# Routing of a mixture of experts done batch by batch, with lists in DRAM, in place of one routing stage

### What does this kernel compute?

```python
# 8 batches of 256 rows of width 256
def L0_cond(x, label, Wi0, Wi1, Wo, sWi0, sWi1, sWo, g0, g1):
    ffn = lambda wi0, wi1, wo: (gelu(x @ wi0) * (x @ wi1)) @ wo
    share = ffn(sWi0, sWi1, sWo)
    expert = ffn(Wi0[label], Wi1[label], Wo[label])          # one expert of 5 per batch
    w = softmax(relu(concat(expert[:, 0], share[:, 0]) @ g0) @ g1)
    return expert * w[:, 0] + share * w[:, 1]
def L0_ffn(x, gamma, beta, router_w, gate_up_w, down_w):     # 8 experts, top 2 per row
    xn = layernorm(x, gamma, beta)
    probs = softmax(xn @ router_w.T)
    topk_p, topk_i = top_k(probs, 2)
    dense_gate = zeros(rows, 8).at[rows, topk_i].add(topk_p)
    for e in range(8):
        gate, up = split((xn * dense_gate[:, e]) @ gate_up_w[e].T)
        out += (silu(gate) * up) @ down_w[e].T
    return x + out
x = x + L0_ffn(L0_cond(x, ...), ...)
x = x + L1_ffn(L1_cond(x, ...), ...)   # a small adapter with a layer norm per batch, then a quantised feed-forward
```

### What does the change do?

The routing stage is gone. Each batch's top two, prefix and places are computed in the first stage, two and three batches behind, in 24 chained VectorE steps with a few more; each batch's rows go to per-expert lists in DRAM by four indirect stores, each of 16 bytes per row. A batch's running count is carried over to the next. The blocks come in three phases: nine from the lists after four batches, eight more after six, the rest after all eight. VectorE makes each phase's short list of experts and starts, and SyncE loads each block's 128 entries, with a semaphore for each of three loads in turn. Normalising and the copy of the turned rows go from VectorE to ScalarE. The exponential of the router goes from ScalarE to GpSimd. The last batch's gate and the routing of the last batches stand between the first blocks, and the first 18 blocks are written out. The loads of the weights of the later stages move behind the table loads. The number of blocks stays 39. The diff below ignores changed indentation and is cut.

```diff
+    PHASES = [(0, 9, 4), (9, 17, 6), (17, NBLK, NB)]
...
+    place_dram = nc.dram_tensor("placed_rows", [NROW, 4], F32).ap()
...
+        def load_entry(sp, i, u):
+            j = i * UNR + u
+            row = sp.value_load(src_i[0:1, bass.ds(j, 1)], min_val=0, max_val=NROW - P)
+            if not (isinstance(i, int) and i == 0):
+                sp.wait_ge(tab_in[u], i * 16)
+            sp.dma_start(tab[:, bass.ds(j * 4, 4)], place_dram[bass.ds(row, P), :]).then_inc(tab_in[u], 16)
+        def load_table(sp, phase):
+            first, end, batches = PHASES[phase]
+            sp.wait_ge(table_ready, phase + 1)
+            sp.wait_ge(routed, 16 * TOPK * TB * batches)
+            loop = -(-first // UNR) if end == NBLK else end
+            for j in range(first, min(end, loop * UNR)):
+                load_entry(sp, j // UNR, j % UNR)
...
             batch(NB - 1)
+            load_table(sp, 0)
             store_xn(NB - 2)
             load_residual(NB - 1)
-                store_xn(NB - 1)
-                sp.wait_ge(xn_stored, 16 * NB)
-                sp.wait_ge(res_stored, 16 * NB)
+            return store_xn
...
+        def route_power(pool, g):
+            pool.wait_ge(shift_done, g + 1)
+            nc.gpsimd.tensor_tensor(ex16, ebase[:, 0:1].unsqueeze(2).to_broadcast([P, TB, E]), lg,
+                                    ALU.pow).then_inc(exp_done, 1)
...
+        def place_rows(pool, held, g):
+            pool.wait_ge(pads_stored, 16)
+            pool.wait_ge(placed, g + 1)
+            nc.gpsimd.tensor_tensor(vals_i[:, :, 2:4], vals_i[:, :, 2:4],
+                                    batch_rows.unsqueeze(2).to_broadcast([P, TOPK * TB, 2]), ALU.add).then_inc(pool_route, 1)
+            hold(pool, held, pool_route, g + 1, (consts, 10))
+            for a in range(TOPK * TB):
+                nc.gpsimd.indirect_dma_start(place_dram, bass.IndirectOffsetOnAxis(
+                    ap=pos_i[:, a:a + 1], axis=0), vals[:, a, :], None).then_inc(routed, 16)
...
+                if not (isinstance(i, int) and i < 3):
+                    place_rows(pool, held, g - 2)
+                gate_power(pool, g)
+                add_residual(pool, g)
+                if not (isinstance(i, int) and i == 1):
+                    if not (isinstance(i, int) and i == 2):
+                        pool.wait_ge(routed, (g - 1) * 16 * TOPK * TB)
+                    route_power(pool, g - 1)
+                if isinstance(i, int) and i == NB - 1:
+                    pool.wait_ge(xn_stored, 16 * PHASES[0][2])
+                    pool.wait_ge(up_done, (NB - 1) * NP + PAIRS)
+                    for u in range(UNR):
+                        gather(u)
+                norm_root(pool, g, lk)
+                norm_affine(pool, g, lk)
...
+                    if p == 2 and not first and not (isinstance(i, int) and i == 1):
+                        turned_out(act, i - 2)
+                    if p == 7 and not first:
+                        normalise(act, i - 1)
...
-                    if slot == 6:
-                        dve.wait_ge(rstd_done, g + 1)
-                        dve.wait_ge(res_done, g + 1)
-                        dve.wait_ge(bn_done, g + 1)
-                        for t in range(TB):
-                            r = nc.vector.tensor_scalar(XN[:, t, :], XN[:, t, :], mv[:, t, 0:1], rstd[:, t:t + 1],
-                                                        ALU.subtract, ALU.mult)
-                        r.then_inc(nrm_done, 1)
...
-                    if slot == 7:
-                        dve.wait_ge(xnt_done, g + 1)
-                        nc.vector.tensor_copy(xnT[:, :, :], pM[:, :].rearrange("p (k s) -> p k s", k=KD)
-                                              ).then_inc(xnTc_done, 1)
...
+            def pick(r):
+                top = gate4[:, r * TB:(r + 1) * TB]
+                lk(v.tensor_reduce(top, p_te, AX, ALU.max))
+                lk(v.tensor_tensor(eq_te, p_te, over_e(top), ALU.is_equal))
+                lk(v.tensor_tensor(eq_te, eq_te, rev, ALU.mult))
+                lk(v.tensor_reduce(k2, eq_te, AX, ALU.max))
+                lk(v.tensor_tensor(oh2[:, r], rev, over_e(k2), ALU.is_equal))
+            if step == "logits":
                 dve.wait_ge(log_done, g + 1)
-                        nc.vector.tensor_scalar(LG[:, bass.ds(g * TB, TB), :],
-                                                pM[:, 0:TB * E].rearrange("p (t e) -> p t e", t=TB),
-                                                1e4, -1e4, ALU.min, ALU.max).then_inc(lg_done, 1)
+                lk(v.tensor_scalar(lg, pM[:, 0:TE].rearrange("p (t e) -> p t e", e=E), 1e4, -1e4, ALU.min, ALU.max))
+                lk(v.tensor_reduce(m2, lg, AX, ALU.max))
+                v.tensor_tensor(lg, lg, over_e(m2), ALU.subtract).then_inc(shift_done, 1)
+            if step == "first":
+                dve.wait_ge(exp_done, g + 1)
+                lk(v.tensor_reduce(s2_e, ex16, AX, ALU.add))
+                lk(v.tensor_scalar(s2_e, s2_e, 1e-8, None, ALU.add))
+                lk(v.reciprocal(r2, s2_e))
+                lk(v.tensor_tensor(p_te, ex16, over_e(r2), ALU.mult))
+                lk(v.tensor_scalar(p_te, p_te, 1e-8, 1.0, ALU.max, ALU.min))
+                pick(0)
+                lk(v.scalar_tensor_tensor(p_te, oh2[:, 0], -4.0, p_te, ALU.mult, ALU.add))
+            if step == "second":
+                pick(1)
+                lk(v.tensor_tensor(M_h.rearrange("p (t e) -> p t e", e=E), oh2[:, 0], oh2[:, 1], ALU.add))
+                v.tensor_tensor(seen[:, E:2 * E], seen[:, 0:E], M_h[:, 0:E], ALU.add).then_inc(mask_done, 1)
+            if step == "place":
+                dve.wait_ge(prefix_done, g + 1)
+                lk(v.tensor_tensor(pos_te, pP.rearrange("p (t e) -> p t e", e=E),
+                                   ecap[:, 0:E].unsqueeze(1).to_broadcast([P, TB, E]), ALU.add))
+                lk(v.tensor_tensor(at2, oh2, pos_te.unsqueeze(1).to_broadcast([P, TOPK, TB, E]), ALU.mult))
+                lk(v.tensor_reduce(pos4.rearrange("p (r t) -> p r t", r=TOPK), at2, AX, ALU.add))
+                lk(v.tensor_copy(pos_i, pos4))
+                lk(v.tensor_scalar(vals[:, :, 0], gate4, 1.0 / (SN * SE), None, ALU.mult))
+                v.tensor_tensor(seen[:, 0:E], seen[:, E:2 * E], M_h[:, E:2 * E], ALU.add).then_inc(base_done, 1)
+                v.tensor_scalar(vals[:, :, 1], gate4, SHE / (SN * SE), None, ALU.mult).then_inc(placed, 1)
...
+            if step == "blocks":
+                exp_f = lg_row[:, 0:n]
+                lk(v.tensor_tensor(cmp, over_j(from_e[:, 1:E + 1]), by_j, ALU.is_le))
...
+                v.tensor_scalar(src_i[:, first:end], exp_f, val_e[:, 0:1], None, ALU.add).then_inc(table_ready, 1)
...
+                    if p == 0 and not (isinstance(i, int) and i < 3):
+                        route_dve(dve, "place", i - 3, linker(dve, route_link, (i - 3) * ROUTE_LINKS + PLACE_AT))
+                    if p in ROUTE_STEPS and not first and not second:
+                        route_dve(dve, ROUTE_STEPS[p], i - 2, rl)
+                    if p in SLOTS_OF_LAST and not first:
+                        gate_dve(dve, held, SLOTS_OF_LAST[p], i - 1, lk)
...
+            SLOTS_OF_LAST = {2: 1, 3: 2, 6: 5}
+            TABLE_STEPS = {0: ["read"], 1: ["counts"], 3: ["blocks"]}
+            ROUTE_STEPS = {4: "logits", 5: "first", 6: "second"}
...
+            if step == "prefix":
+                pe.wait_ge(mask_done, g + 1)
+                nc.tensor.matmul(pP, upper_h[:, :], M_h, start=True, stop=False, skip_group_check=True)
+                nc.tensor.matmul(pP, ones_h[:, :], seen, start=False, stop=True,
+                                 skip_group_check=True).then_inc(prefix_done, 1)
+            if step == "count":
+                pe.wait_ge(base_done, g + 1)
+                nc.tensor.matmul(pC, ones_h[:, :], seen[:, 0:E], start=True, stop=True,
+                                 skip_group_check=True).then_inc(count_done, 1)
...
-                for p in range(LAG):
-                    down(NB - 1, NP - LAG + p)
-                gate("columns", NB - 1)
-                gate("transpose", NB - 2)
-                gate("hidden", NB - 1)
-                gate("logits", NB - 2)
-                keep_warm(pe, pG[1], 20)
-                gate("transpose", NB - 1)
-                gate("logits", NB - 1)
...
-            @blk.tensor
-            def _(pe):
-                keep_warm(pe, pG[1], 30)
-                pe.wait_ge(mask_done, 1)
...
-                for a in range(NA):
-                    if a % ACH == 0:
-                        pe.wait_ge(slots_done, a // ACH + 1)
-                    last = nc.tensor.matmul(pR[:, 0:3 * NBLK], onehot_slot[:, a, :],
-                                            blk_vals[:, a].rearrange("p v j -> p (v j)"),
-                                            start=(a == 0), stop=(a == NA - 1))
-                last.then_inc(table_done, 1)
-                keep_warm(pe, pM, 6)
...
```

(244 more changed lines are left out.)

1070 lines of the change are left out of this document (472 added, 598 removed).

### What did one profiled run look like?

One profiled execution on the slowest core, in us unless ns is written; L12 is line 12 of the kernel. 1 busy time (PEld: TensorE's weight loads), 2 busy tenths in 40 slices (PEclk: granted clock), 3 DMA queues, 4 the chain that ended last, 5 costly groups with the idle time before them and its releaser, 6 DMA issues. The chain is left out here.

```text
span 616.9 us, 13081 instructions
## 1 busy us (share of the span) xinstructions
PE 575.3 (93%) x4239; PEld 426.1 (69%) x4240; DVE 428.3 (69%) x759; ACT 288.6 (47%) x429; POOL 166.2 (27%) x252
## 2 busy tenths in 40 slices
PE   7899999999999999997868998999999997997993
PEld 4788889888888888884454665666666664563362
DVE  2969998888888888886682443444545662478994
ACT  3866764655464645652102332333333333286952
POOL 1000121212030201214003553545555542642001
PEclk9999999999999999997999998999999999598999
DMA  7894354453636355421002347111111113500004
GB/s 251 305 334 152 106 170 156 155 201 110 206 109 221 136 174 183 136 102 41 27 1 62 88 153 238 60 60 60 51 60 60 61 44 111 186 2 0 1 1 137
DMA packets 51852, 72.60 MB, mean 118 GB/s; under 512 B 9140, under 2 KB 42292, under 8 KB 51828
## 3 DMA queue, kind: packets, MB, share of 16 engines
q1 hardware_dynamic: 48084, 62.05, 30.7%
q0 software_dynamic: 3744, 10.23, 5.1%
HBM read 60.86 MB, written 11.40 MB: 117 GB/s over the span
## 5 line engine op out<-in xcount | busy, mean ns | idle before, releaser
L635 PE MATMUL psum_half<-xt_area,ffn_area 128*128 (+1 forms) x512 | 139.6, 273 | 1.9 <-DVE ffn_area L498 1.4
L637 PE MATMUL psum_half<-xt_area,ffn_area 128*128 (+1 forms) x512 | 139.5, 273 | 0.0
L636 PE MATMUL psum_half<-xt_area,ffn_area 128*128 (+1 forms) x512 | 139.5, 273 | 0.0
L462 ACT ACTIVATE gelu_g<-psum_half 128x512 f32<-128x512 f32 x64 | 38.1, 596 | 87.9 <-PE psum_half L637 87.8
L658 PE MATMUL psum_half<-ffn_area,hid_hl 128*128 128x256 f16 x256 | 69.8, 273 | 1.1 <-DVE hid_hl L578 1.1
L661 PE MATMUL psum_half<-ffn_area,hid_hl 128*128 128x256 f16 x256 | 69.8, 273 | 0.0
L660 PE MATMUL psum_half<-ffn_area,hid_hl 128*128 128x256 f16 x256 | 69.8, 273 | 0.0
L587 DVE SCALAR_TENSOR_TENSOR ffn_area<-stage,ffn_area 128x1024 f16<-128x1024 f32 x46 | 62.4, 1373 | 3.9 <-ACT ffn_area L475 3.0
L1114 DVE SCALAR_TENSOR_TENSOR hid<-psum_half,xb_sb,gelu_g 128x512 f32<-128x512 f32 x39 | 29.3, 751 | 47.8 <-PE psum_half L1175 47.6
L1173 PE MATMUL psum_half<-moe_area,S_out 128*128 x156 | 59.1, 379 | 1.0 <-DVE S_out L1099 1.0
L1174 PE MATMUL psum_half<-moe_area,S_out 128*128 x156 | 59.1, 379 | 0.0
(11 more groups left out here) (231 smaller groups left out, 1109.7 us busy)
## 6 DMA issues: line engine op xcount, KB each, us to landing
stage<-in_Wi SPq DMA_DIRECT2D x16, 1024.0 KB, 4.9
stage<-in_guT SPq DMA_DIRECT2D x8, 1024.0 KB, 5.0
stage<-in_Wo SPq DMA_DIRECT2D x7, 1024.0 KB, 6.4
ffn_area<-moe_rows SPq DMA_DIRECT2D x16, 256.0 KB, 4.0
xt_area<-in_dnT SPq DMA_DIRECT2D x6, 512.0 KB, 7.2
xb_sb<-in_x SPq DMA_DIRECT2D x8, 256.0 KB, 2.7
residual_rows<-xb_sb SPq DMA_DIRECT2D x8, 256.0 KB, 7.1
xn_rows<-XN SPq DMA_DIRECT2D x8, 256.0 KB, 7.3
```

The source lines that it names most:

```text
L635: nc.tensor.matmul(o, wh[:, k, f], XTh[:, k, tok], start=(k == 0), stop=False)
L636: nc.tensor.matmul(o, wh[:, k, f], XTl[:, k, tok], start=False, stop=False)
L637: last = nc.tensor.matmul(o, wl[:, k, f], XTh[:, k, tok], start=False, stop=(k == KD - 1))
```

### How fast was the old version?

| what | before |
|---|---|
| median of 3 runs | 617.63 us (616.31 to 621.13) |
| the profiled execution, its own time | 618.93 us |
| span of the profiled execution | 616.9 us |
| TensorE matmul busy | 575.3 us, 93% of the span |
| VectorE busy | 428.3 us, 69% |
| ScalarE busy | 288.6 us, 47% |
| GpSimd busy | 166.2 us, 27% |
| mean granted TensorE clock | 0.973 of full |

### What happened to the run time?

Slower: a run takes 1.6% more time than it did.

| what | before | after |
|---|---|---|
| median (20 runs each) | 614.22 us | 623.50 us |
| ratio, 95% interval | | 1.0156 (1.0137 to 1.0175) |
| the profiled execution, its own time | 618.93 us | 622.77 us |
| span of the profiled execution | 616.9 us | 621.0 us |
| first stage, to the last hidden tile | 277.9 us | 316.1 us |

The account below looks back on a forecast made before the run. The prediction took TensorE to bound the kernel before and after; 43 us saved between the stages, less 9 for first-stage stalls, 6 for chains in the blocks and 4 for last gate and gathers, gained 24 us: 594 us, range 578 to 611.

Parts of the forecast that it names:

- the hole: Between first stage and first block, where TensorE has little to do: closing it was to take about 43 us off.
- the stall in the first stage: In the first stage, VectorE's added small steps were to cost 1.5 us for each of six batches, 9 us.
- normalising and the turned copy: In each batch of the first stage, work leaving VectorE, counted as 1.5 us less for it.
- VectorE's chains: In the first 13 blocks, moved gate and routing steps ahead of the low half: about 0.5 us each, 6 us.
- the last gate's matmuls and late gathers: Among the blocks, last gate's matmuls and gathers delayed behind the new stores on GpSimd: an estimated 4 us.
- The way to the other side: VectorE limits first stage at 37 us a batch (24 us), holds 17 blocks up 1.3 us each (22 us): 625 us; chance 0.09.

### Why was the prediction wrong?

**The main cause.** The first stage gave back 38 of the 43.5 us that were saved. A steady batch went from 33.8 to 40.7 us, in two parts. First, 27 small chained VectorE steps a batch make VectorE, and no longer TensorE, the limit: the same number of steps that compute nothing, put into the kernel before, made a batch 38.2 us and the kernel 28 us slower (643.95 us). Second, ScalarE now normalises in the last of a batch's eight steps and stands 1.16 us until GpSimd has the root of the layer norm; that stop makes a batch 2.8 us longer, 1.3 in that step and 1.5 in a step in which the granted clock fell to 0.50. Computing the layer norm's statistics ahead of the router's second choice, with the same work everywhere, took the stop away: 37.95 us a batch and 611.0 us, which cannot be told from the kernel before. The blocks added another 13.8 us.

**Right: the hole.** The way from the last hidden tile of the first stage to that of the first block was forecast to shrink by 43 us, and went from 53.8 to 10.4 us, by 43.5.

**Wrong: the stall in the first stage.** This is the step that failed. The prediction let VectorE "stand at 32 us of 33" a batch, and counted "1.5 us of stall for each of six batches, 9 us". It measured 3.8 us once and 6.3 to 7.2 us five times, 38 in all. The sum of busy time was nearly right: 33.3 us were measured, 1 us of it a small operation that was held up beside GpSimd. The use made of it failed. Busy time was taken as if it could fill the batch, but a chained step of 0.17 us came every 0.204 us, and VectorE had to wait for hidden tiles of the steps around. With those added steps alone it was busy 34.0 us, was held by its own work and gaps for some 36.5, and the batch took 38.2 us. Dealing the same steps out to the emptier steps gave back 1.0 us of the 4.4, so they are mostly a load, and a crowd only in part. The Trainium skill, "VectorE: DVE Perf Modes", section "The TRN2 errata — SBUF-src ops pay a fixed extra latency per instruction", says that each instruction carries a fixed cost and that many small tiles pay it each time. The trace agrees: 0.17 us for 16 elements a partition, 0.69 for 512.

**Missing: what moving work to ScalarE does.** The prediction counted normalising and the turned copy as 1.5 us off VectorE and gave no price to their arrival elsewhere. Alone, in the kernel before, the move cost a batch nothing (33.86 us): TensorE went on with hardly a pause (0.3 us in two batches). Where VectorE had become the limit, ScalarE's stop reached it as 1.3 us in the last step of a batch. In each of the last five batches the granted clock also fell from 1.00 to 0.50 for 3.4 us, which made another step 1.5 us longer; in the trace without the stop it fell in two of the five. What sets off the fall in one batch and not in another is not shown. With normalising put back on VectorE, which then had 1.5 us more to do, the kernel took 610.1 us, 13 less than with the whole change.

**Too low by 4 us: the blocks.** Forecast were 6 us for VectorE's chains and 4 us for the last gate's matmuls and late gathers; measured were 13.8 us. The first term was about right: in the first 13 intervals between blocks TensorE waited 5.4 us for the low half of the hidden tile, and eleven small steps in each of the first 13 blocks of the kernel before made it wait 5.0 us there and lengthened a usual block by 0.7 us (forecast 0.5). The second was too small: TensorE was busy 6.8 us longer in these intervals, while its waits for gathers did not grow (2.4 us, 2.6 before). An example from the changed kernel is the block in which 15 operations stand ahead of the low half that the down matmul waits for (first, third, last of them, then the low half):

```profile
343.91 0.42 DVE L655 BATCH_NORM_STATS2 tiny<-XN 128x6 f32<-128x256 f32 x1
...
344.82 0.18 DVE L657 BATCH_NORM_AGGREGATE tiny<-tiny 128x2 f32<-128x6 f32 x1
...
347.25 0.15 DVE L751 TENSOR_TENSOR book<-book,spread 1x8 f32<-1x8 f32 x1
347.44 0.69 DVE L1227 TENSOR_TENSOR hid_hl<-psum_half,hid_hl 128x512 f16<-128x512 f32 x1
```

**The way to the other side.** The prediction's rival, VectorE limiting the first stage at 37 us a batch and the blocks 1.3 us longer, gave 625 us; the result was 623.5. It had the right mechanism for the larger part of the loss, and nothing of ScalarE's stop or the clock. That it came so near is in part luck: its 24 us for the stage measured 38, its 22 for the blocks 13.8, and its terms make 621 us unless the 4 us for the last gate are added. A chance of 0.09 was too low for it, with 32 of 33 us already in the sum.

### What carries over to other kernels?

Before work is moved into a stage, compare the second busiest engine's step-by-step time with the limit's, with the pitch of chained operations and its waits, and not with its busy time alone: here VectorE at 29.1 busy of 33.8 us left TensorE without a pause, and at 34.0 of 38.2 us it was the limit. A move that is free while another engine is the limit can cost once the limit has shifted, so two changes that are made together are to be priced together. In a chain over several engines, start first what another engine must finish: one order turned round was worth 11 to 12.5 us here.

### What did the runs show of the hardware that was not expected?

A 16-wide VectorE operation with two inputs took 1.14 us, not 0.18, beside a GpSimd operation on other tiles; first GpSimd, then VectorE, of the changed kernel:

```profile
263.38 1.26 POOL L457 TENSOR_TENSOR xb_sb<-xb_sb,XN 128x512 f32<-128x512 f32 x1 [4.96 <-DVE XN L651]
264.91 2.91 POOL L461 TENSOR_TENSOR book<-tiny,book 128x16 f32<-128x16 f32 x1 [0.26 <-DVE book L679]
```

```profile
263.33 0.17 DVE L678 TENSOR_REDUCE book<-book 128x2 f32<-128x16 f32 x1
263.54 1.14 DVE L679 TENSOR_TENSOR book<-book 128x16 f32<-128x16 f32 x1
```

VectorE's operation ended at 264.68 us, GpSimd's at 264.64. The Trainium skill, "GPSIMD Engine Reference", section "1. Specifications", says that GpSimd shares its SBUF interfaces with VectorE, in contention with VectorE instructions of two SBUF inputs; the trace agrees: this operation took 1.05 to 1.16 us in each of the first stage's six batches that have it, and 0.23 us twice among the blocks, where no such GpSimd operation ran beside it. GpSimd's exponential of 16 elements a partition took 2.91 us, more than twice its addition of 512 (1.26 us).
